# Attention plus ternary FFN on eight cores: the last row tile's squares, rounding, turning, second product and output row done in pieces

**Profiler page.** One profiled execution on the slowest core, in us unless ns is written; L12 is line 12 of the kernel. 1 busy time (PEld: TensorE's weight loads), 2 busy tenths in 40 slices (PEclk: granted clock), 3 DMA queues, 4 the chain that ended last, 5 costly groups with the idle time before them and its releaser, 6 DMA issues.

```text
span 2962.1 us, 53878 instructions; the slowest of 8 cores (2948.7 to 2962.1 us)
## 1 busy us (share of the span) xinstructions
PE 2827.1 (95%) x18434; PEld 1320.8 (45%) x18434; DVE 2380.5 (80%) x4044; ACT 1635.5 (55%) x1928; POOL 415.6 (14%) x1096
## 2 busy tenths in 40 slices
PE   4899999999976999999999999999999999999996
PEld 2444444444432444444444444444444444444442
DVE  3588888888777888888888888888888888888884
ACT  2788799999843444444444444444444444444442
POOL 3111111111001111111111111111111111111110
PEclk9999999999988999999999999999999999999998
DMA  8898878777763233233233233232332332332322
GB/s 157 205 235 232 228 175 209 195 200 197 204 198 88 58 79 80 67 81 80 66 83 78 65 85 76 66 86 74 72 82 72 76 80 70 79 79 68 80 63 57
DMA packets 547999, 334.97 MB, mean 113 GB/s; under 512 B 480400, under 2 KB 492688, under 8 KB 544400
## 3 DMA queue, kind: packets, MB, share of 16 engines
q1 hardware_dynamic: 496480, 215.59, 30.1%
q10 hardware_dynamic: 31744, 75.51, 9.0%
q0 software_dynamic: 19504, 40.42, 6.2%
HBM read 197.21 MB, written 75.50 MB: 92 GB/s over the span
## 4 chain that ended last, share of the span: by engine, by line
PE 89%; ACT 3%; DMA 3%; DVE 2%; issue 2%; ACTq 0%; SPq 0%; POOL 0%; DVEq 0%; POOLq 0%
PE pF L562 29%; PE pH L494 29%; PE pj L411 13%; PE pY L543 7%; PE pj L422 6%; DMA xs<-x 1%; PE pS L438 1%; PE pO L450 1%; PE pG L479 1%; PE pX L390 1%; DMA wst<-w1T 1%; ACT kT L587 1%; ACT kT L586 0%; ACT qT L587 0%; ACT qT L586 0%
## 5 line engine op out<-in xcount | busy, mean ns | idle before, releaser
L494 PE MATMUL pH<-w,uT 128*128 128x512 fp8e4 x4096 | 972.6, 381 | 5.7 <-ACT uT L646 3.2
L562 PE MATMUL pF<-w,gT 128*128 128x512 fp8e4 x4096 | 967.5, 380 | 6.6 <-DMA gT<-gq 4.6
L655 ACT ACTIVATE hb<-hb 128x512 f32<-128x512 f32 x512 | 319.9, 626 | 1019.3 <-DVE hb L884 1018.5
L494 PEld LDWEIGHTS pH<-w,uT 128*128 128x128 bf16 x4096 | 401.7, 98 | 493.3 <-issue 15.2
L562 PEld LDWEIGHTS pF<-w,gT 128*128 128x128 bf16 x4096 | 401.2, 98 | 491.9 <-issue 10.5
L411 PE MATMUL pj<-tT,wq 128*128 128x512 bf16 x2048 | 480.0, 382 | 12.9 <-DVE vn L747 3.5
L884 DVE SCALAR_TENSOR_TENSOR hb<-pH,two,b1b 128x512 f32<-128x512 f32 x512 | 380.5, 744 | 135.2 <-PE pH L494 124.6
L889 DVE TENSOR_REDUCE gm<-hb 128x1 f32<-128x512 f32 x512 | 346.5, 677 | 20.6 <-ACT hb L655 19.6
L697 ACT ACTIVATE gq<-gq,mmag 128x1024 bf16<-128x1024 f16 x256 | 289.7, 1133 | 5.3 <-DVE gq L905 5.3
L411 PEld LDWEIGHTS pj<-tT,wq 128*128 128x128 bf16 x2048 | 187.9, 98 | 227.5 <-issue 27.0
L422 PE MATMUL pj<-wq,tT 128*128 128x512 bf16 x1024 | 234.0, 379 | 8.1 <-ACT kT L587 5.6
(11 more groups left out here) (103 smaller groups left out, 2856.4 us busy)
## 6 DMA issues: line engine op xcount, KB each, us to landing
wst<-w1T ACTq DMA_DIRECT2D x64, 512.0 KB, 6.9
wst<-w2T ACTq DMA_DIRECT2D x64, 512.0 KB, 6.5
xb<-x SPq DMA_DIRECT2D x64, 512.0 KB
out<-fb SPq DMA_DIRECT2D x64, 512.0 KB
xs<-x POOLq DMA_DIRECT2D x120, 256.0 KB, 7.2
vscr<-vn SPq DMA_DIRECT2D x128, 128.0 KB, 6.8
vh<-vscr SPq DMA_DIRECT2D x128, 128.0 KB, 7.2
oscr<-oT SPq DMA_DIRECT2D x16, 1024.0 KB, 9.0
```

The lines of the kernel that those rows point to most:

```text
L494: ins = t.matmul(pH[:, n % 3, :], uT[b % 2][:, et, :], w1[:, ch, et, :], start=(et == 0), stop=(et == 7))
L562: ins = t.matmul(pF[:, 512 * half:512 * half + 512], gT[c % 2][:, kt, :], w2[:, kt, 512 * half:512 * half + 512], start=(kt == 0), stop=(k ...
L655: s.activation(hb[:, 512 * c:512 * c + 512], hb[:, 512 * c:512 * c + 512], ACT.Gelu).then_inc(SM["gE"], 1)
```

**Old kernel.**

| what | us |
|---|---|
| median of three runs | 2967.17 |
| the profiled execution | 2963.63 |
| its span, slowest core (core 2) | 2962.1 |
| spans of the eight cores | 2948.7 to 2962.1 |
| PE busy in the span | 2827.1 (95%) |
| last gelu ends | 2908.20 |
| second product of tile 62 | 2910.32 to 2924.29 |
| second product of tile 63 | 2928.91 to 2945.08 |
| DVE and POOL from there to the finished output row | 2945.25 to 2951.71 |
| of these: evacuation, two statistics, row multiply, row subtract | 1.28, 0.69 + 0.68, 1.28, 0.75 |
| last store issued, end of the span | 2951.8, 2962.1 |

**Computes.**

```python
x = x + _layernorm(_L0_attn_ref(_layernorm(x), Wqkv, bqkv, Wo, bo))
x = x + _layernorm(_L0_ffn_ref(_layernorm(x), w1, b1, w2, b2))

def act_quant(x):            # per row
    scale = 127.0 / clip(max(abs(x)), 1e-05)
    return clip(round(x * scale), -128.0, 127.0) / scale
def bitlinear(x, w, b):      # weight_quant(w): -1, 0 or 1 times mean(abs(w))
    return einsum('bsd,fd->bsf', act_quant(rmsnorm(x)), weight_quant(w)) + b
h = gelu(bitlinear(x, w1, b1))     # 1024 -> 4096
return bitlinear(h, w2, b2)        # 4096 -> 1024
```

**Modification.** Only tile 63 is handled differently.

- ACT sums the squares in four pieces of 1024 columns, each behind the second, fourth, sixth and eighth gelu; DVE adds the four sums in a short reduce. Before, it was one pass of 4096 columns behind the eighth gelu.
- DVE rounds columns 0 to 1023 and 1024 to 2047 separately, and ACT removes the constant from each. DVE rounds columns 2048 to 4095 and removes the constant itself.
- Two DMA transposes, one for each half of `gT`, stand in the place of one.
- The second product runs both column halves over the first 16 of 32 row blocks, then the left half of `pF` over the other 16, then the right half. DVE evacuates each half and takes its statistics separately.
- The output row is formed and stored in column halves, the left by SyncE's queue, the right by ACT's queue.

The diff, cut to its core:

```diff
@@ -294,19 +294,32 @@
                     sp.wait_ge(SM["fR"], q - 1)
                 sp.dma_start_transpose(out=gT[q % 2][:], in_=gq[:].bitcast(BF16)).then_inc(SM["gL"], 16)
 
+            def turn_g_last():
+                q = nt - 1
+                sp.wait_ge(SM["gC"], 4 * q + 2)
+                sp.wait_ge(SM["fR"], q - 1)
+                sp.dma_start_transpose(out=gT[q % 2][:, 0:16], in_=gq[:, 0:2048].bitcast(BF16)).then_inc(SM["gL"], 16)
+                sp.wait_ge(SM["gD"], 1)
+                sp.dma_start_transpose(out=gT[q % 2][:, 16:32], in_=gq[:, 2048:4096].bitcast(BF16)).then_inc(SM["gLh"], 16)
+
             for it in range(1, nt + 3):
                 a, q = it - 3, it - 1
                 if it + 3 < nt:
                     load_o(it + 3)
-                if 0 <= q < nt:
+                if 0 <= q < nt - 1:
                     turn_g(q)
-                if 0 <= a < nt:
+                if q == nt - 1:
+                    turn_g_last()
+                if a == nt - 1:
+                    sp.wait_ge(SM["oH"], 1)
+                    sp.dma_start(out=rows(dout, a)[:, :, 0:512], in_=fb[a % 2][:, 0:512]).then_inc(SM["oSt1"], 16)
+                elif 0 <= a < nt:
                     sp.wait_ge(SM["oR"], a + 1)
                     sp.dma_start(out=rows(dout, a), in_=fb[a % 2][:]).then_inc(SM["oSt%d" % (a % 2)], 16)
                 if it + 2 < nt:
                     load_xb(it + 2)
             sp.wait_ge(SM["oSt0"], 8 * nt)
-            sp.wait_ge(SM["oSt1"], 8 * nt)
+            sp.wait_ge(SM["oSt1"], 8 * nt + 16)
 
         def pool_prog(g):
             own = Own(g, SM["gO"])
...
@@ -376,7 +389,10 @@
                     own.wait()
                     g.tensor_tensor(ra[y % 2][:], pt[6][:], rz[y % 2][:], ALU.mult).then_inc(SM["pRz"], 1)
                 if 0 <= b < nt:
-                    g.wait_ge(SM["sQ"], b + 1)
+                    if b < nt - 1:
+                        g.wait_ge(SM["sQ"], b + 1)
+                    else:
+                        g.wait_ge(SM["sQt"], 1)
                     own.done(g.tensor_scalar(pt[7][:], ssg[b % 2][:], 1.0 / FF, EPS, ALU.mult, ALU.add))
                     own.wait()
                     g.tensor_tensor(rg[b % 2][:], pt[7][:], nh, ALU.pow).then_inc(SM["pRg"], 1)
...
@@ -557,6 +573,22 @@
                                 t.wait_ge(SM["oE"], nt)
                             if c >= 1:
                                 t.wait_ge(SM["fE"], c)
+                        if c == nt - 1:
+                            if ch < 4:
+                                order = [(kt, half) for kt in range(4 * ch, 4 * ch + 4) for half in range(2)]
+                            else:
+                                order = [(kt, ch // 6) for kt in range(16 + 8 * (ch % 2), 24 + 8 * (ch % 2))]
+                            if ch == 4:
+                                t.wait_ge(SM["gLh"], 16)
+                            for kt, half in order:
+                                ins = t.matmul(pF[:, 512 * half:512 * half + 512], gT[c % 2][:, kt, :],
+                                               w2[:, kt, 512 * half:512 * half + 512],
+                                               start=(kt == 0), stop=(kt == 31))
+                            if ch == 5:
+                                ins.then_inc(SM["fH"], 1)
+                            if ch == 7:
+                                ins.then_inc(SM["fR"], 1)
+                            continue
                         for kt in range(4 * ch, 4 * ch + 4):
                             for half in range(2):
                                 ins = t.matmul(pF[:, 512 * half:512 * half + 512], gT[c % 2][:, kt, :],
...
@@ -690,9 +722,16 @@
             abs_z(1)
             square(0)
             evac_u(1)
+            def square_piece(k):
+                s.wait_ge(SM["gE"], 8 * (nt - 1) + 2 * k + 2)
+                s.activation(yb[:, 0:512].bitcast(BF16), hb[:, 1024 * k:1024 * k + 1024], ACT.Square,
+                             accum_out=bny[:, k:k + 1]).then_inc(SM["sQ"], 1)
+
             def centre_g(q, part):
                 if part == 0:
                     s.wait_ge(SM["gR"], q + 1)
+                if q == nt - 1 and part == 1:
+                    s.wait_ge(SM["gR"], q + 2)
                 piece = gq[:, 1024 * part:1024 * part + 1024]
                 s.activation(piece.bitcast(BF16), piece, ACT.Identity, bias=mmag[:, 0:1]).then_inc(SM["gC"], 1)
 
...
@@ -701,14 +740,18 @@
                 for c in range(8):
                     if b < nt:
                         gelu(b, c)
-                    if q < nt and c < 4:
+                    if b == nt - 1 and c % 2:
+                        square_piece(c // 2)
+                    if q < nt and c < (2 if q == nt - 1 else 4):
                         centre_g(q, c)
                     if c == 3 and y < nt:
                         abs_z(y)
                 if y < nt:
                     evac_u(y)
-                if b < nt:
+                if b < nt - 1:
                     square(b)
+            s.wait_ge(SM["oR"], nt)
+            s.dma_start(out=rows(dout, nt - 1)[:, :, 512:1024], in_=fb[1][:, 512:1024]).then_inc(SM["oSt1"], 16)
 
         def vector_prog(v):
             own = Own(v, SM["vO"])
...
@@ -785,7 +828,26 @@
                                         pO[:, bank, :].rearrange("p (c t h l) -> p c t h l", c=4, t=4, l=2))
                 ins.then_inc(SM["oE"], 1)
 
+            def f_evac_last():
+                a = nt - 1
+                for h in range(2):
+                    cols = slice(512 * h, 512 * h + 512)
+                    if h == 0:
+                        v.wait_ge(SM["fH"], 1)
+                        v.wait_ge(SM["oSt%d" % (a % 2)], 16 * (a // 2))
+                    else:
+                        v.wait_ge(SM["fR"], nt)
+                    v.scalar_tensor_tensor(fb[a % 2][:, cols], pF[:, cols], k2[a % 6][:, 0:1], b2b[:, cols],
+                                           ALU.mult, ALU.add).then_inc(SM["fE"], 1)
+                    v.wait_ge(SM["fE"], a + 1 + h)
+                    own.done(v.bn_stats(bnf[:, 6 * h:6 * h + 6], fb[a % 2][:, cols]))
+                own.wait()
+                v.bn_aggr(mvf[a % 2][:], bnf[:]).then_inc(SM["dF"], 1)
+
             def f_evac(a):
+                if a == nt - 1:
+                    f_evac_last()
+                    return
                 v.wait_ge(SM["fR"], a + 1)
                 if a == 0:
                     v.wait_ge(SM["b2L"], 16)
...
@@ -831,6 +893,15 @@
                 v.wait_ge(SM["pRf"], a + 1)
                 own.done(v.scalar_tensor_tensor(cf[:], mvf[a % 2][:, 0:1], rf[a % 2][:, 0:1], cy[a % 6][:],
                                                 ALU.mult, ALU.add))
+                if a == nt - 1:
+                    for h in range(2):
+                        cols = slice(512 * h, 512 * h + 512)
+                        own.done(v.scalar_tensor_tensor(fb[a % 2][:, cols], fb[a % 2][:, cols], rf[a % 2][:, 0:1],
+                                                        zb[a % 5][:, cols], ALU.mult, ALU.add))
+                        own.wait()
+                        v.tensor_scalar(fb[a % 2][:, cols], fb[a % 2][:, cols], cf[:, 0:1], None,
+                                        ALU.subtract).then_inc(SM["oR" if h else "oH"], 1)
+                    return
                 own.done(v.scalar_tensor_tensor(fb[a % 2][:], fb[a % 2][:], rf[a % 2][:, 0:1], zb[a % 5][:],
                                                 ALU.mult, ALU.add))
                 own.wait()
...
@@ -891,6 +962,9 @@
 
             def g_quant(b):
                 own.wait()
+                if b == nt - 1:
+                    v.wait_ge(SM["sQ"], b + 4)
+                    v.tensor_reduce(ssg[b % 2][:], bny[:, 0:4], AX, ALU.add).then_inc(SM["sQt"], 1)
                 own.done(v.tensor_reduce(gmx[:], gm[:], AX, ALU.max))
                 own.wait()
                 v.wait_ge(SM["pRg"], b + 1)
...
@@ -901,6 +975,17 @@
                 own.wait()
                 own.done(v.scalar_tensor_tensor(gca[:], rg[b % 2][:], 127.0, grc[:], ALU.mult, ALU.mult))
                 own.wait()
+                if b == nt - 1:
+                    v.wait_ge(SM["gL"], 16 * b)
+                    for part in range(2):
+                        cols = slice(1024 * part, 1024 * part + 1024)
+                        v.tensor_scalar(gq[:, cols], hb[:, cols], gca[:, 0:1], MAGIC,
+                                        ALU.mult, ALU.add).then_inc(SM["gR"], 1)
+                    own.done(v.tensor_scalar(gq[:, 2048:4096], hb[:, 2048:4096], gca[:, 0:1], MAGIC, ALU.mult, ALU.add))
+                    own.wait()
+                    v.tensor_scalar(gq[:, 2048:4096].bitcast(BF16), gq[:, 2048:4096], MAGIC, None,
+                                    ALU.subtract).then_inc(SM["gD"], 1)
+                    return
                 v.wait_ge(SM["sQ"], b + 1)
```

(8 more changed lines are left out.)

**Effect.** Run time stayed within half a per cent, down by 0.29%.

| | before | after |
|---|---|---|
| median time, us (22 runs each) | 2965.61 | 2958.26 |
| the profiled execution: us; span of its slowest core | 2963.63; 2962.1 | 2957.57; 2956.0 |
| spans of the eight cores, us | 2948.7 to 2962.1 | 2942.6 to 2956.0 |
| PE busy on the slowest core | 2827.1 (95%) | 2812.4 (95%) |

By these medians the change saves 7.35 us. Of the 22 runs, 2 before and 5 after were 3% to 16% longer, by a slower state of the chip that either kernel can meet; without such runs the medians are 2965.4 and 2957.7, 7.7 us apart, and the ratios and the medians of the experiments leave them out. The ratio is 0.9971 (95% interval 0.9962 to 0.9980), so the kernel is faster by about 0.3%; the upper end of the interval touches the bound of 0.2%.

What follows compares the result with a forecast made beforehand. The prediction took the serial tail behind the last hidden chunk, where TensorE waits, as the bound. Its terms, 3.0 + 2.3 + 1.25 - 0.4 + 1.0, about 7.2 us saved, gave 2960.0 us, range 2957.0 to 2963.8.

Steps and rivals of the forecast that it cites:

- last product starts sooner: Tile 63's second product, held by the transpose: two transposes let it start near 2925.9 instead of 2928.91, 3.0 us sooner.
- evacuation, statistics and row in halves: Behind the last product: DVE's last evacuation and statistics halved, 1.25 us less; output row in two halves, about 0.4 us more.
- the clock's term: Tile 63's second product: after only 1.6 us idle it takes about 13.9 us at full clock, 2.3 us less.
- The forecast's doubt: Tail: short idle lowers the clock again, halved store lands no sooner; 3.3 us lost, about 2963.3 (within 0.2%: chance 0.31).
- the store's term: Final store: 256 KB instead of 512 moves behind the last subtract, estimated at 1 us less.
- the squares in four pieces: Tile 63's squares on ACT: ACT is free early, but DVE is busy until 2911.8; scale at most 0.2 us sooner.
- the distance between both transposes and the need: Tile 63's transposes: the first lands near 2924.7 even at 6.9 us; the second is needed only 32 matmuls later.

**Why the prediction came out, and which of its terms did not.**

The forecast was 2960.0 us, 7.2 us less than before; measured were 7.35 us less by the medians of all runs, and 7.33 us in the mean of the cores' tails (from the start of the last gelu to the end of the span). The total held, but two of its terms were wrong by more than a microsecond each, in opposite directions, and the reason given for one of them was wrong too. By terms, each measured on every core of the profiled executions:

| term | forecast, us | measured, us |
|---|---|---|
| last product starts sooner | 3.0 | 3.0 (21.26 to 21.45 became 18.34, from the start of the last gelu) |
| lower clock avoided | 2.3 | 0.9 in the mean of the cores |
| evacuation, statistics and row in halves | 0.85 net | 0.7 |
| store | 1.0 | 2.6 |

**The main cause is the earlier start of the last second product (tile 63's, 3.0 us), followed by the last store (2.6 us).** The forecast said that the transpose of the whole row held the product, and that with two transposes the evacuation of tile 62 would be the limit, at an idle time of 1.6 us. That is what the trace has: idle time of 1.61 us, released by DVE, where 4.5 to 4.7 us stood before, released by the transpose. With rounding and turning in pieces alone, and the rest of the kernel as before, the product starts at the same place (18.33 us from the start of the last gelu on six cores, instead of 21.3) and the tail is 3.7 us shorter in the mean of the cores (3.0 for the start, the rest for the clock), ratio 0.9984 (0.9974 to 0.9995). The forecast had the first transpose issued 10.2 us behind the start of the last gelu (at 2917.8 on a core where that was 2907.57); measured were 10.11 us.

**The step that failed first is the clock's term.** The forecast took 2.3 us from one core: the product of 16.17 us less the 13.9 expected. Of the other seven, four had 15.66 to 16.09 us, and three had 13.97 and met the lower clock in the product before it, where it was free: that product ended while the transpose was still on its way. The mean price was 1.15 us. It was measured on the kernel before by keeping TensorE busy with added matmuls in both idle times (1.98 us before tile 62's product, 4.6 us before the last): all sixteen products then took 13.97 us and the tail fell from 53.55 to 52.40 us. And the change does not remove all of it. On one core of eight it came back in tile 62's product, where it is no longer free, since the last product now starts as soon as that one is evacuated: the core pays its 1.7 us in full, and it is the slowest core of the profiled execution. Net, 1.15 less 0.2 is 0.9 us. The forecast's doubt was about the new, short idle time before the last product ("the short idle time is enough to lower the clock again"): behind those 1.61 us the clock stayed up on all eight cores. What it did not price is the idle time of 1.98 us one product earlier, which the kernel before has as well. How many cores meet the lower clock there differs between executions: one of eight in the profiled one, 4 of 32 over the four kernels in which the last product starts early.

The Trainium skill's page "TensorE: Matmul & The Clock Gate", section "What's actually happening", says that the throttled clock is the default and that activity releases it, and that the monitor runs freely and does not reset with the kernel. The traces agree with the first: with matmuls added in both idle times, the last product took 13.97 us on all eight cores instead of 15.66 to 16.17 on five. They fit the second, in that the same idle time of 1.98 us stood before a product of 13.97 us on five cores and of 15.66 us on three; that the monitor's own rhythm is what told these cores apart is shown by no run here.

**The second is the store's term.** The forecast took 1.0 us off, as a guess, because 256 KB instead of 512 would move behind the last subtract (the operation that finishes the output row). From the end of the last subtract to the end of the span it was 10.3 to 10.6 us and is 7.7 to 7.9: 2.6 us. With the last store put back to one transfer in the changed kernel it was 10.4 us again and the tail 2.7 us longer. Two queues are not the reason: with both halves issued by SyncE it was 7.7 us as well. The Trainium skill's page "DMA: Bandwidth & Descriptors", section "Issuing engines are not separate DMA queues", says that transfers run on the same 16 DMA engines whichever engine starts them; the tail of 46.00 us with one queue agrees, beside 46.02 with two (the mean of the seven cores without a stretch at the lower clock). The reason did not hold either. The left half was issued 1.2 us before the last subtract ended, and its first packet moves 1.2 us behind its issue, so all 512 KB still move behind the subtract. They start 1.26 us sooner with respect to it and take 7.1 to 7.3 us instead of 8.5 to 8.7. Why they move faster in two parts was not tried.

**Held:** the halved evacuation and statistics less the cost of the row in halves, 0.85 forecast and 0.7 measured. DVE's row takes 2.60 us in halves (row multiply of the left half to subtract of the right) where it took 2.14 whole, and what stands before it is 1.2 us shorter.

**Held, but for its size:** the squares in four pieces. The forecast gave them at most 0.2 us at the scale of the row (the factor of its rounding), since DVE is busy with tile 61 until then. The first transpose is issued 0.4 us sooner with them than with one pass, and the last product starts at the same time; they are worth nothing here. The same holds for the distance between both transposes and the need: the first was issued 8.2 us before the last product began, so the first half of the transpose has slack.

That the total came out is luck in part: 1.4 us too much for the clock and 1.6 us too little for the store cancel. A reader should take from it that a right total does not show right terms.

**What to carry to other kernels.**

In a serial tail, follow the last product's releaser: a transfer that waits for a whole row can be cut until another wait takes over, and cutting beyond that (here the squares) gives nothing. Issue the last output in parts, so that its movement begins sooner; one queue is enough. Look in the trace at when the first packet moves, and not only at when the transfer is issued: here a half that was issued early had not begun to move when the last operation ended. Take the price of a lowered clock from all cores, not from the slowest, and look whether each stretch at the lower clock lies where somebody waits for it.

**What the runs showed of the hardware.**

- The lower clock follows idle times of TensorE, but not each of them. Over the eight kernels measured here: behind 1.98 us of idle time before tile 62's product it fell on 10 of 56 cores (15.66 us instead of 13.97); behind 1.61 us before the last product on none of 32; behind 4.5 to 4.7 us on 12 of 12. On the four cores where the product before had itself begun at the lower clock, an idle time of about 3 us was followed by full clock.
- The last store of 512 KB took 10.3 to 10.6 us from the last subtract to the end of the span: 1.3 us to the first packet, 8.5 to 8.7 us of movement (62 GB/s), 0.6 us to the end. Two stores of 256 KB, the first issued 1.2 us before the last subtract ended, took 7.7 to 7.9 us: 7.1 to 7.3 us of movement (74 GB/s) and 0.6 us. The second half's first packet came 3.8 to 3.9 us behind its issue, when the first half had nearly moved. No run tried smaller parts.
- The two transposes of 128 x 2048 occupied SyncE's queue for 1.55 and 3.46 us, together no longer than the 4.73 us of the whole one by more than 0.3 us. Why the second takes twice the first was not tried.
- Why the first transpose came 0.4 us sooner with the squares in pieces was not settled. POOL starts on the sum of the squares 4.6 us behind the last gelu's start in both kernels and is done 5.8 us behind it; DVE takes the result up 0.1 us later with pieces and 0.5 us later with one pass.
